# Edge attention with edges on partitions, in a chain of graph networks on one core

### Which function is being tuned?

```python
def gt_layer(x, ntype, etype, src, dst, Wk, Wq, Wv, Wa, Watt, Wmsg, pri, skip, g, b):
    k, q, v = (typed_linear(x, ntype, W).reshape(n, 8, 16) for W in (Wk, Wq, Wv))
    kT = einsum('nhd,htdo->nhto', k, Watt)          # every node with every one of 32 relations
    vT = einsum('nhd,htdo->nhto', v, Wmsg)
    kw, m = kT[src, :, etype], vT[src, :, etype]    # one row per edge
    a = einsum('ehd,ehd->eh', kw, q[dst]) * pri[:, etype].T / 4
    ex = exp(a - segment_max(a, dst)[dst])          # softmax over the edges of a node
    att = ex / segment_sum(ex, dst)[dst]
    hag = segment_sum(m * att[:, :, None], dst)
    ...                                             # typed linear, skip, layernorm
```

### What was edited?

`attention` is written anew, with edges on partitions and features on columns. For each tile of 128 edges a mask (`mate`: edge against edge, 1 where both end at the same node) is made on VectorE from a rank of each edge inside its tile. TensorE multiplies it with the query rows, which gives each edge its query, and later with the messages, which gives each edge the sum over its node within the tile. Maxima and exponents are computed once per chunk of four groups, on logits turned to 128 x 128. Nodes that go over the edge of a tile are joined by a closing sequence at the end of the stage, which writes 392 rows of `att_sums`. The gather indices are kept in SBUF for all groups (`K.kvrow`), in place of a load per group. A new stage `tile_index` makes ranks, indices and tile links. `relation_table` also stores the queries by node and writes the query of each tile's first edge into `query_rows`. The broadcast of the mask `K.same` leaves the first stage and stands at the start of `edge_sums`, which now comes after the last linear layer of the first network. The loops of `attention` are written out instead of a loop on the engines.

```diff
 def graph_index(nc, K, D):
-            sp.dma_start(D.kvrow.rearrange("(p c) -> p c", p=P), row[:, :]).then_inc(back, 16)
-            sp.wait_ge(back, 48)
-            sp.dma_start(K.same[:, :], D.same.partition_broadcast(P)).then_inc(back, 16)
...
+def tile_index(nc, K, D):
+            sp.dma_start(dst[:, :, :], D.dst.rearrange("(g j c) -> g j c", j=J, c=P)).then_inc(loaded, 16)
...
+            for j in range(J):
+                link(nc.vector.tensor_tensor_scan(rank[:, j, :], fresh[:, j, :], fresh[:, j, :], 0.0, ALU.add, ALU.max))
...
+            link(nc.vector.tensor_scalar(K.kvrow[:, :], src[:, :], RELS, None, ALU.mult))
+            link(nc.vector.tensor_tensor(K.kvrow[:, :], K.kvrow[:, :], ety[:, :], ALU.add))
 def edge_sums(nc, K, D, turns):
+            for i in range(MARKS):
+                part = slice(i * (EP // MARKS), (i + 1) * (EP // MARKS))
+                sp.dma_start(K.same[:, part], D.same[part].partition_broadcast(P)).then_inc(marked, 16)
...
+            dve.wait_ge(marked, 16 * MARKS)
 def relation_table(nc, K, D, tag, wk, wv, key, value, query, turns, place_turns=()):
+            pool.wait_ge(query_out, 16)
+            for j in range(J):
+                nc.gpsimd.indirect_dma_start(opens[:, j, :], None, D.query_nodes, ...)
             count_turns(nc, K, D, pool, turns, added, placed, place_turns)
...
+            sp.dma_start(D.query_nodes.rearrange("(t p) d -> p t d", p=P), query[:, :, 0:P]).then_inc(query_out, 16)
 def attention(nc, K, D, tag):
+    RR, RS, RQ, LAG = 10, 8, 4, 6
...
         @block.gpsimd
+            for g in range(G):
+                if g >= RR:
+                    pool.wait_ge(shared, g - RR + 1)
                 for j in range(J):
+                    t = g * J + j
+                    nc.gpsimd.indirect_dma_start(rows[g % RR][:, j, :], None, D.table,
+                                                 bass.IndirectOffsetOnAxis(ap=K.kvrow[:, t:t + 1], axis=0)).then_inc(rows_in[g % RR], 16)
...
         @block.tensor
+            def expand(g):
+                for j in range(J):
+                    last = nc.tensor.matmul(pq[g % 2][:, j * P:(j + 1) * P], mate[g % RS][:, j, :], query[g % RQ][:, j, :], ...)
+            def add_up(h):
+                for j in range(J):
+                    nc.tensor.matmul(po[h % 2][j // 2][:, j % 2 * V:(j % 2 + 1) * V], mate[h % RS][:, j, :], message[h % 2][:, j, :], ...)
+                    last = nc.tensor.matmul(pt[h // CHUNK % 2][:, col:col + 2], message[h % 2][:, j, 0:P], mate[h % RS][:, j, 0:P:P - 1], ...)
+            for g in range(G + LAG):
+                if g + 1 < G:
+                    expand(g + 1)
...
+                if g >= LAG:
+                    add_up(g - LAG)
         @block.scalar
+            def put_out(h):
+                for i in range(2):
+                    nc.scalar.activation(out[k][:, 2 * i:2 * i + 2, :]..., po[h % 2][i][:, 0:2 * V], ACT.Copy)
+                act.dma_start(sums[h], out[k][:, :, :]).then_inc(stored[k], 16)
         @block.vector
+            def pair_up(g):
+                nc.vector.tensor_tensor(mate[g % RS][:, :, :], rank[:, g * W:(g + 1) * W].rearrange("p (j e) -> p j e", j=J),
+                                        K.rank_own[:, :, g:g + 1].broadcast_to([P, J, P]), ALU.is_equal).then_inc(alike, 1)
+            def score(g):
+                nc.vector.tensor_tensor(prod[g % 2][:, :, :], rows[g % RR][:, :, 0:P], pq[g % 2][:, :]..., ALU.mult)
+                nc.vector.tensor_reduce(logit[c % 2][:, at:at + J * HEADS], prod[g % 2]..., AX.X, ALU.add)
+            def share_out(h):
+                nc.vector.tensor_tensor(message[h % 2][:, :, 0:P]..., rows[h % RR][:, :, P:2 * P]..., by_edge[c % 2]..., ALU.mult)
+            for g in range(G + LAG):
+                if g + 1 < G:
+                    pair_up(g + 1)
+                if g < G:
+                    score(g)
+                for c in range(CHUNKS):
+                    if g == final(c):
+                        find_top(c)          # two scans and a difference, 128 x 128
+                    if g == final(c) + 1:
+                        count_up(c)          # two scans, four small products
+                if g >= LAG:
+                    share_out(g - LAG)
...
-                nc.vector.tensor_tensor_scan(qx[u][:, :], K.same[:, bass.ds(g * W, W)], pq[:, :], ...)
-                nc.vector.tensor_tensor_scan(den[u][:, :], decay[u][:, :], weight[u][:, :], ...)
-                nc.vector.tensor_tensor_scan(run[u][:, :], decay[u][:, :], message[:, :], ...)
-                nc.vector.tensor_tensor_scan(b[u][:, :], pshift[:, :], bias[k][:, :], ...)
 def build(nc, D, out):
                 graph_index(nc, K, D)
+                tile_index(nc, K, D)
                 slot_index(nc, K, D, hx)
...
-            edge_sums(nc, K, D, range(38, TURNS))
...
             linear(nc, K, "ff", a, ...)
+        edge_sums(nc, K, D, range(38, TURNS))
```

More of the change, by code:

```diff
@@ L32 @@
 WIPE = EP // PIECES
+MARKS = 7
+CHUNK = 4
+CHUNKS = -(-G // CHUNK)
 class Stage:
@@ L1434, in attention @@
[L1434 to L1451, removed]
@@ new lines, in attention @@
+        back, tallied, picked, spread, weighed, shared, summed, copied, kept = (
+            s.sem(x) for x in ("back", "tallied", "picked", "spread", "weighed", "shared", "summed", "copied", "kept"))
+        joined, lifted, flipped, fixed, sent, held = (s.sem(x) for x in ("joined", "lifted", "flipped", "fixed", "sent", "held"))
+        rank = s.sb("rank", [P, EP], U8)
+        bias = s.sb("bias", [P, CHUNKS * P + 1], BF16)
+        same = s.sb("same", [P, CHUNKS * P + 1], BF16)
+        rows = [s.sb(f"rows{k}", [P, J, 2 * P]) for k in range(RR)]
@@ new lines, in attention @@
+        mate = [s.sb(f"mate{k}", [P, J, P]) for k in range(RS)]
+        query = [s.sb(f"query{k}", [P, J, P]) for k in range(RQ)]
+        prod = [s.sb(f"prod{u}", [P, J, P]) for u in range(2)]
+        logit = [s.sb(f"logit{u}", [P, CHUNK * J * HEADS]) for u in range(2)]
+        rise = s.sb("rise", [P, P])
+        top = [s.sb(f"top{u}", [P, P]) for u in range(2)]
+        less = [s.sb(f"less{u}", [P, P]) for u in range(2)]
+        weight = [s.sb(f"weight{u}", [P, P]) for u in range(2)]
+        tally = [s.sb(f"tally{u}", [P, 2, P]) for u in range(2)]
@@ new lines, in attention @@
+        by_edge = [s.sb(f"by_edge{u}", [P, P]) for u in range(2)]
+        pick = [s.sb(f"pick{u}", [P, 4, HS]) for u in range(2)]
+        message = [s.sb(f"message{u}", [P, J, V]) for u in range(2)]
+        out = [s.sb(f"out{k}", [P, J, V]) for k in range(3)]
+        edge_stat = s.sb("edge_stat", [P, 4, TILES])
+        edge_sum = s.sb("edge_sum", [P, 2, TILES])
+        fix = message[0][0:G, :, :]
+        pq = [s.ps(f"pq{u}") for u in range(2)]
+        pt = [s.ps(f"pt{u}") for u in range(2)]
@@ L1454, in attention @@
+        po = [[s.ps(f"po{u}{i}") for i in range(2)] for u in range(2)]
         rows_d = D.query_rows.rearrange("(g j p) d -> g p j d", j=J, p=P)
         sums = D.att_sums.rearrange("(g j p) d -> g p j d", j=J, p=P)
-        kvrow = D.kvrow.rearrange("(g j p) -> g p j", j=J, p=P)
+        hall = [rows[i // 2][:, :, :].rearrange("p j d -> p (j d)")[:, i % 2 * W:i % 2 * W + TILES + 1] for i in range(11)]
+        peak, run_sum, run_den = hall[0], hall[1], hall[2]
+        decay, share, own, past, peer, mine, less_own = (x[:, 0:TILES] for x in hall[3:10])
@@ L1457, in attention, with width, final @@
+        closing = [edge_sum[:, 0, :], edge_stat[:, 2, :]]
         block = s.block()
+        def width(c):
+            return min(G - c * CHUNK, CHUNK) * J * HEADS
+        def final(c):
+            return min(G, c * CHUNK + CHUNK)
         @block.sync
         def _(sp):
[L1461 to L1479, removed]
@@ L1480, in _ @@
-            groups(sp, step)
-            for g in (G - 2, G - 1):
-                marks(g // 4, g % 4, g * W)
+            for g in range(G):
+                if g >= RQ:
+                    sp.wait_ge(expanded, g - RQ + 1)
+                sp.dma_start(query[g % RQ][:, :, :], rows_d[g]).then_inc(query_in[g % RQ], 16)
+                if g == 1:
+                    whole = (CHUNKS - 1) * CHUNK * W
+                    for h in range(HEADS):
+                        sp.dma_start(bias[h:P:HEADS, 0:(CHUNKS - 1) * P].rearrange("p (c i) -> p c i", i=P),
+                                     D.start_bias[0:whole].rearrange("(c t i) -> t c i", t=CHUNK * J, i=P)).then_inc(marked, 16)
+                        sp.dma_start(bias[h:width(CHUNKS - 1):HEADS, (CHUNKS - 1) * P:CHUNKS * P],
+                                     D.start_bias[whole:EP].rearrange("(t i) -> t i", i=P)).then_inc(marked, 16)
@@ L1551, in _ @@
-            turn_in(0, 0)
-            turn_in(0, 1)
-            groups(pe, step, tail=step)
-            subtract((G - 1) % 4, G - 1, False)
-            for h in range(G - 3, G):
-                turn_back(h % 4, h, False)
+            def expand(g):
+                pe.wait_ge(alike, g + 1)
```

(122 more changed lines are left out.)

407 lines of the change are left out of this document (224 added, 183 removed).

### Where does the old version spend its time?

One profiled execution on the slowest core, in us unless ns is written; L12 is line 12 of the kernel. 1 busy time (PEld: TensorE's weight loads), 2 busy tenths in 40 slices (PEclk: granted clock), 3 DMA queues, 4 the chain that ended last, 5 costly groups with the idle time before them and its releaser, 6 DMA issues. The chain is left out here.

```text
span 4730.9 us, 55441 instructions
## 1 busy us (share of the span) xinstructions
PE 3172.2 (67%) x13407; PEld 1842.3 (39%) x13407; DVE 2656.0 (56%) x4389; ACT 1375.4 (29%) x2742; POOL 2207.9 (47%) x1935
## 2 busy tenths in 40 slices
PE   0045896878872578678888363388858878848795
PEld 0023553555542355355555242134324434424342
DVE  4222665999984255499999573300237776750204
ACT  0002332555544133245554431150112222210001
POOL 5027884666643488666665377200046655520000
PEclk9995556999995655599999555589868898968897
DMA  9846997677752499866665295136324444416371
GB/s 365 340 132 204 368 371 237 192 192 193 192 144 53 162 337 378 273 182 191 190 193 163 59 304 149 35 117 248 110 80 130 129 121 126 124 36 253 139 282 50
DMA packets 799479, 892.36 MB, mean 189 GB/s; under 512 B 269209, under 2 KB 680143, under 8 KB 758783
## 3 DMA queue, kind: packets, MB, share of 16 engines
q1 hardware_dynamic: 443536, 547.25, 35.4%
q0 software_dynamic: 118784, 157.26, 13.4%
q10 hardware_dynamic: 237056, 186.68, 11.7%
HBM read 465.68 MB, written 425.32 MB: 188 GB/s over the span
## 5 line engine op out<-in xcount | busy, mean ns | idle before, releaser
L1493 POOL DMA_INDIRECT att_rows<-table,att_idx x784 | 816.0, 1041 | 477.8 <-issue 214.9
L1253 POOL DMA_INDIRECT matrix<-count,place x392 | 636.8, 1624 | 166.7 <-issue 117.1
L1853 POOL DMA_INDIRECT msg_rows<-rows,msg_idx x392 | 402.1, 1026 | 264.1 <-issue 128.3
L1413 PE MATMUL tab_bank<-wk,tab_kv 32*128 32x256 f32 x1600 | 414.8, 685 | 130.5 <-DVE tab_part L1343 89.2
L1343 DVE COPY tab_part<-tab_bank 128x512 f32<-128x512 f32 x400 | 266.1, 687 | 356.6 <-DMA table<-tab_part 154.9
L1544 PE MATMUL att_pshift<-att_prod,headsum 128*128 128x512 f32 x392 | 226.3, 660 | 237.4 <-DVE att_b L1614 194.4
L1413 PE MATMUL tab_bank<-wv,tab_kv 32*128 32x256 f32 x1600 | 358.3, 618 | 0.0
L1397 ACT ACTIVATE tab_part<-tab_bank 128x512 f32<-128x512 f32 x400 | 222.2, 594 | 443.1 <-DMA table<-tab_part 281.6
L1413 PEld LDWEIGHTS tab_bank<-wk,tab_kv 32*128 32x128 f32 x1600 | 202.9, 298 | 312.4 <-DVE tab_part L1343 201.7
L1131 PE MATMUL gsum_acc<-gsum_cells,h_rows 128*128 128x512 f32 (+1 forms) x700 | 286.2, 561 | 16.2 <-DMA gsum_cells<-matrix 16.2
L1894 PE MATMUL msg_pm<-msg_prod,down 128*128 128x512 f32 x392 | 218.3, 680 | 78.4 <-DVE msg_total L1978 40.6
(11 more groups left out here) (294 smaller groups left out, 6055.7 us busy)
## 6 DMA issues: line engine op xcount, KB each, us to landing
table<-tab_part SPq DMA_DIRECT2D x200, 1024.0 KB
gsum_cells<-matrix SPq DMA_DIRECT2D x50, 1604.0 KB
att_sums<-att_out ACTq DMA_DIRECT2D x196, 272.0 KB
att_query<-query_rows SPq DMA_DIRECT2D x196, 256.0 KB
matrix<-zero ACTq DMA_DIRECT2D x25, 1604.0 KB
nb_cells<-matrix SPq DMA_DIRECT2D x25, 1604.0 KB
query_rows<-zero ACTq DMA_DIRECT2D x14, 1792.0 KB
tab_keys<-cells SPq DMA_DIRECT2D x98, 256.0 KB
```

The costliest lines, as they stand in the source:

```text
L1253: nc.gpsimd.indirect_dma_start(D.matrix, bass.IndirectOffsetOnAxis(ap=K.place[:, col:col + 1], axis=0), K.count[:, col:col + 1], None, com ...
L1413: last = nc.tensor.matmul(bank[q % 2 * 4 + quad][:, k * (W // 2):(k + 1) * (W // 2)], kv[u][rows, k, :], w[rows, q * 8:q * 8 + 8, :].rearr ...
L1493: nc.gpsimd.indirect_dma_start(rows[k][:, j, :], None, D.table, bass.IndirectOffsetOnAxis(ap=idx[k][:, j:j + 1], axis=0)).then_inc(rows_in ...
L1853: nc.gpsimd.indirect_dma_start(rows[k][:, j, :], None, D.rows, bass.IndirectOffsetOnAxis(ap=idx[k][:, j:j + 1], axis=0)).then_inc(rows_in[ ...
```

### What were the times without the change?

| what | value |
|---|---|
| time, median of 3 runs | 4737.03 us |
| profiled execution: its own time | 4732.6 us |
| profiled execution: span of the trace | 4730.9 us |
| busy: TensorE matmul / VectorE / ScalarE / GpSimd | 67% / 56% / 29% / 47% of the span |
| moved by DMA | 892.36 MB, mean 189 GB/s |
| first layer: table stage, attention | 398 to 761 us, 761 to 1386 us |
| second layer: table stage, attention | 1600 to 1965 us, 1965 to 2610 us |

### Did it help?

Slower: a run takes 6.3% more time than it did.

The change made the kernel slower. It takes 5037.34 us, the median of ten runs (5018.47 to 5056.19), beside 4737.74 us for the kernel before, so 1.063 times as long (95% interval 1.0605 to 1.0657). The prediction was 4600 us.

A forecast was written before the change was run, and what follows sets the result against it. With VectorE relieved, GpSimd's gathers were to bound attention: about 520 us plus 30 us, 550 per layer in place of 635, gaining 170 us in all. Less costs given back, net about 135 us: 4600 us, range 4500 to 4720.

The forecast's parts named there:

- VectorE at 6.3 us a group sets the pace before, and needs 3.5 us after: Attention: scans leave VectorE; four passes of 0.69 us and 0.7 us of small work a group remain, 3.5 us.
- GpSimd's gathers cost 1.04 us and 0.3 us of issue: Attention: four gathers per group stay, 1.04 us each plus about 0.3 us idle for issue, and GpSimd becomes the pace.
- TensorE: twelve products a group, about 3 us at the clock of 0.97, which leaves the gathers as the pace: Attention: two sets of 512-column products at 1.02 us and four narrow ones, about 3 us a group, below the gathers.
- If TensorE falls to half clock, 6 us a group and 620 us a layer, some 4750 us: Attention, strongest rival: gaps in TensorE's work halve its clock, 3 us become 6 a group; slower in all had 0.10.
- 30 us for start and closing together: Attention, per layer: 30 us for filling, the drain of six groups and the new closing steps on tile edges.
- Given back: 23 us for the mask broadcast in the edge sums, 5 us a layer in the table stage, the new index stage for nothing: Outside attention: 6.4 MB broadcast no longer hidden, query copies and opening rows; index stage roughly cancels against the broadcast leaving stage one.
- The stage times that the forecast started from: Attention before the change: two stages of 625 and 645 us, taken as 635 us per layer.
- 98 groups at four gathers each, 520 us a layer: Attention: GpSimd's 392 gathers, 1.04 us and about 0.3 us of issue each, need about 520 us per layer.
- 392 gathers, 520 us: Attention: the same gather bound per layer, to which 30 us were added for about 550 us.

### Why was the prediction wrong?

The main cause of the measured loss is TensorE's share of the new attention. Its products of float32 masks run at half clock and take 5.6 us per group of 512 edges, and with only eight mask buffers TensorE and VectorE wait for each other on top of that. The two attention stages took 780 and 770 us where they had taken 652 and 659, 239 us of the 276.5 us by which the profiled span grew. With the mask products in bfloat16, all else unchanged, the ratio to the kernel before fell from 1.063 to 1.013; with ten masks in place of eight alone, to 1.040; with both, to 1.003. With three quarters of the gathers left out the changed kernel still took 5046 us, with every step as long as before to 0.1 us, so the gathers have no part in its steady state.

Point by point:

- *VectorE at 6.3 us a group sets the pace before, and needs 3.5 us after.* Right. Its passes of 512 columns took 0.68 to 0.69 us, the four scans of a chunk 0.40 to 0.42 us. Where nothing else held it (bfloat16 masks, ten of them, a quarter of the gathers) VectorE ran 98% busy at 12.4 us for four groups, 3.1 us a group.
- *GpSimd's gathers cost 1.04 us and 0.3 us of issue.* Right in size: 1.01 and 0.30 us. Wrong in role. In the changed kernel GpSimd waits 391 us for buffers.
- *TensorE: twelve products a group, about 3 us at the clock of 0.97, which leaves the gathers as the pace.* This is the step that failed, in its clock and in its overlap. The price of the products was about right: in a 7 us stretch of the changed kernel in which the granted clock was 0.99, the queries of a group took 1.16 us and the sums 2.0. But that clock belonged to another mix of work. Before, the granted clock reached 1.00 in attention, with TensorE busy 200.34 us of 250; after, TensorE is busy exactly as long in the same stretch, which is a coincidence, and the granted clock is 0.53. There a group takes 5.6 us. And the forecast let TensorE and VectorE overlap freely, where they take turns: a normal step, from one group's mask to the next, is 6.4 us and four groups take 29.0, where sixteen gathers at 1.31 us would take 21.
- *If TensorE falls to half clock, 6 us a group and 620 us a layer, some 4750 us.* This rival named the state that came, and its 6 us were right (5.6). Its price was too low, because it took TensorE to work without a break. A step is 6.4 us, since the next mask waits for TensorE's last product and TensorE then 0.79 us for the mask; two steps of four are 8.6 and 7.6 us with the transposes of a chunk of four groups. The first sum starts 69 us into the stage (777 to 846 us), the 98 groups then take 680 us, and the closing takes 30 us: 779 us. The prediction allowed 30 us for start and closing together. In those 69 us GpSimd issues its first 40 gathers in one row (777.25 to 827.57), and the first steps last 9 to 17 us; VectorE waits up to 15.5 us there for something that has no record. No run tells why. The forecast gave a kernel that doesn't get faster 0.14 in all (0.04 for the same time, 0.10 for slower), which was too low as well: the kernel before already showed a stage of narrower float32 products at half clock. In its table stages (products of 256 columns) TensorE was busy 285.87 us of 363 in the first layer at a granted clock of 0.52, and 267.43 of 365 in the second at 0.55.
- *Given back: 23 us for the mask broadcast in the edge sums, 5 us a layer in the table stage, the new index stage for nothing.* Right in sum, not in each part. Outside attention the span grew by 38 us: 16 ahead of the first attention, 1 between the layers and 21 behind the second. Of the 16, the first table stage starts 9 us later and lasts 6.5 us longer; the second lasts 4 us longer. The broadcast is issued at 3036.03 us and the first scan starts at 3055.72, 20 us later. But from the first gather behind the second attention to the next layernorm both kernels take 367 us, so no net loss shows there; the 21 us come in later stages, and their cause stays open.

The stage times that the forecast started from (625 and 645 us, 635 in the mean) left out the storing of the last groups: counted to the first gather of the next stage they were 652 and 659. That doesn't change which step failed.

Would the forecast have come true with a cheap TensorE? No: with bfloat16 masks, ten of them, the kernel only drew level (1.003). Here the gathers do hold the pace, at about 25 us for 16 of them, where 16 times 1.25 us is 20. In these variants TensorE's signals come up to 14 us after its recorded work, inside unbroken rows of gathers or just behind them. With a quarter of the gathers the signals come on time and the kernel takes 4251 us. So "98 groups at four gathers each, 520 us a layer" also left out what gathers do to others. That they hold the kernel is shown by taking them away; by what mechanism stays open.

What the clock alone costs is seen only in short stretches of the changed kernel: one step at the upper level took 5.95 us where it takes 8.6 at the lower. No run has the upper level throughout. Two extra products per group raised the clock to 0.79 in the records and the time fell by less than 1%; they add work of their own, and late signals of TensorE appear there too (VectorE's masks wait 114 us for them from 800 to 1500 us).

### What carries over to other kernels?

When work moves from one engine to TensorE, price its products, weight loads included, at both levels of the clock, and don't carry over the clock of a stage whose work was different. Then walk through one step with the buffer counts: if the next mask may only be written when the last product of the step has been read, two engines that seemed to overlap take turns, and the step is the sum of their parts. A bound by one engine's busy time ("392 gathers, 520 us") is a floor and not a forecast, until a run shows that the others keep up beside it.

### What did the runs show of the hardware?

- The same busy share can have either clock: 200.34 of 250 us at 1.00 with products of 512 columns and transposes of 128, and at 0.53 with products of 128, 136 and 2 columns. Loading weights took 132.03 us in the first and 188.40 in the second. The Trainium skill, in "TensorE: Matmul & The Clock Gate", Part 1, says that half rate is the default and that activity releases it. Busy time in the records was not enough for that here.
- At the upper level the eight matmuls that give a group its queries took 1.16 us, at the lower level 2.08 us.
- A float32 weight load of 128 columns took 0.32 us in the mean, nearly all at half clock, and each float32 product with a mask has two; in bfloat16 it took 0.11 to 0.14 us, once. The Trainium skill, in "TensorE: Matmul & The Clock Gate", section "LDWEIGHTS (loading the stationary operand)", gives columns divided by 1.2 in ns, by which 0.107 us is an estimate for 128 columns: the bfloat16 loads come near it, and the float32 loads take three times as long.
- Signals of TensorE came up to 14 us late during unbroken rows of gathers or just behind them, and on time once three quarters of the gathers were gone, though DMA then moved 219 GB/s in place of 171.
